# Cross-attention with the context rows on the partitions, ahead of a state-space layer and a mixture of experts

### What is the reference?

```python
def _xattn(text_hidden, vision_tokens, vision_mask, Wq, Wk, Wv, Wo):
    N_HEADS, N_KV_HEADS, HEAD_DIM, GROUPS = 16, 8, 128, 2       # D_TEXT 256, D_VISION 128
    q = (text_hidden @ Wq).reshape(B, T_text, N_HEADS, HEAD_DIM).transpose(0, 2, 1, 3)
    k = (vision_tokens @ Wk).reshape(B, T_vis, N_KV_HEADS, HEAD_DIM).transpose(0, 2, 1, 3)
    v = (vision_tokens @ Wv).reshape(B, T_vis, N_KV_HEADS, HEAD_DIM).transpose(0, 2, 1, 3)
    k, v = jnp.repeat(k, GROUPS, axis=1), jnp.repeat(v, GROUPS, axis=1)
    scores = jnp.einsum('bhtd,bhsd->bhts', q, k) / scale
    scores = jnp.where(vision_mask[:, None, None, :], scores, -jnp.inf)
    attn = jnp.nan_to_num(jax.nn.softmax(scores, axis=-1), nan=0.0)
    out = jnp.einsum('bhts,bhsd->bhtd', attn, v)
    return out.transpose(0, 2, 1, 3).reshape(B, T_text, N_HEADS * HEAD_DIM) @ Wo

x = x + _xattn(_layernorm(x), ctx_1024, mask, Wq, Wk, Wv, Wo)   # x (2, 128, 256), ctx (2, 2048, 128)
x = x + _ssm(_layernorm(x), ...)                                # a state-space layer
x = x + _moe(_layernorm(x), ...)                                # 16 experts, two taken
return x
```

### What does the change do?

The scores now come out transposed: a chunk of 128 context rows is loaded and the 256 query columns of a pair are streamed, so a bank holds two chunks of 128 rows x 256 (both heads). ScalarE copies a bank to SBUF with the scale and the mask as a bias for each partition. VectorE keeps a running maximum over the chunks; the last maximum over partitions is had by two transpositions and one reduction, and two fp32 products with the identity spread its negative over the partitions. VectorE adds it to the scores, ScalarE takes exponentials of four chunks at once, and they are loaded as they are, as the stationary operand of plain fp32 products with the context that has a column of ones behind it (129 columns), so that the sum of the exponentials comes out beside the context. The transpositions of the exponentials and their splitting fall away. The context sums are divided by VectorE, transposed (two for a pair), split and projected as before; the output adds up in one PSUM bank over all pairs, without ScalarE's division and GpSimd's additions. Score banks go round three PSUM banks, and the sums of a pair follow about a pair and a half behind its scores.

Of lines that go, none is shown here: the listing of the kernel before has them.

```diff
+PIECE = 4
+SHIFT_AT, EXP_AT = ((2, 3, 4, 6), (3, 4, 5, 6)), ((3, 4, 5, 7), (4, 5, 6, 7))
+CTX = P + 1
...
+        ctx_one = a_sb("ctx_one", [P, ST, CTX])
+        pen = a_sb("pen", [P, ST])
+        upper = a_sb("upper", [P, 2, 2 * P])
+        top = a_sb("top", [P, 2 * P])
+        below = a_sb("below", [P, 2 * P])
...
+        y_acc = tr_ps[:, 1, 0:D]
+        turned_ps, shift_ps = tr_ps[:, 0, 0:2 * P], tr_ps[:, 0, 2 * P:4 * P]
+        def last_turn(h):
+            return turned_ps[:, 0:P] if h == 0 else pv_ps[:, 0:P]
+        def pv_bank(i):
+            return (pv_ps[:] if i % 2 == 0 else sc_ps[:, 3])[:, 0:2 * CTX].rearrange("p (h e) -> p h e", h=2)
...
+            pool.memset(ctx_one[:, :, P:CTX], 1.0).then_inc(one_ok, 1)
+            for j in range(2, NB):
+                pool.wait_ge(ctxT_in[j], 16)
+                js = slice(j * BANK, (j + 1) * BANK)
...
+            def turn_mask():
+                pe.wait_ge(pick_ok, 1)
+                pe.wait_ge(bias_ok, 1)
+                nc.tensor.matmul(pv_ps[:, 0:ST], bias16[:], pick16[:], start=True, stop=True).then_inc(pen_ps, 1)
...
+            def bank_scores(i, b):
+                bank = NB * 2 * i + b
+                if b == 0:
+                    pe.wait_ge(qk_ok, i + 1)
+                if i == 0:
+                    pe.wait_ge(ctxT_low, b // 2 + 1)
+                if bank >= 3:
+                    pe.wait_ge(copied, bank - 2)
+                for c in range(2):
+                    dst, chunk = sc_ps[:, bank % 3, c * 2 * P:(c + 1) * 2 * P], slice((2 * b + c) * P, (2 * b + c + 1) * P)
+                    last = split_products(dst, ctxT_hi[:, chunk], ctxT_lo[:, chunk], qk_hi[:, i % 2], qk_lo[:, i % 2], True, True)
+                last.then_inc(scores, 1)
+            def turn_top(i):
+                pe.wait_ge(topped, i + 1)
+                if i >= 3:
+                    pe.wait_ge(outT_ok, i - 2)
+                for h in range(2):
+                    last = nc.tensor.transpose(turned_ps[:, h * P:(h + 1) * P], top[:, h * P:(h + 1) * P], ident[:])
+                last.then_inc(top_ps, 1)
+            def spread_top(i):
+                pe.wait_ge(negmax, i + 1)
+                for h in range(2):
+                    last = nc.tensor.matmul(shift_ps[:, h * P:(h + 1) * P], nmax[:, i % 2, h:h + 1].broadcast_to([P, P]), ident[:],
+                                            start=True, stop=True)
+                last.then_inc(spread, 1)
+            summed = [0]
+            def context_sums(chunks):
+                for _ in range(chunks):
+                    i, t = divmod(summed[0], ST)
+                    summed[0] += 1
+                    if t == 0:
+                        if i == 0:
+                            pe.wait_ge(ctx_in, 16)
+                            pe.wait_ge(one_ok, 1)
+                            pe.wait_ge(pen_ok, 1)
+                        if i >= 2:
+                            pe.wait_ge(ctxn_ok, i - 1)
+                    pe.wait_ge(exps, ST * i + t + 1)
+                    for h in range(2):
+                        last = nc.tensor.matmul(pv_bank(i)[:, h], st[i % 3][:, t, h * P:(h + 1) * P], ctx_one[:, t],
+                                                start=(t == 0 and h == 0), stop=(t == ST - 1 and h == 1))
+                    if t == ST - 1:
+                        last.then_inc(pv, 1)
+            def turn_context(s):
+                assert summed[0] >= (s + 1) * ST
+                pe.wait_ge(below_ok, min(s + 2, NKV))
+                for h in range(2):
+                    pe.wait_ge(ctxn_ok, s + 1 + (h if s == LAST else 0))
+                    last = nc.tensor.transpose(last_turn(h) if s == LAST else turned_ps[:, h * P:(h + 1) * P], ctx_n[:, h], ident[:])
+                    if s == LAST:
+                        last.then_inc(ctxn_ps, 1)
+                if s < LAST:
+                    last.then_inc(ctxn_ps, 1)
...
                 pe.wait_ge(v_ok, s + 1)
                 for h in range(2):
                     ts, ws = slice(h * P, (h + 1) * P), slice(P + h * D, P + (h + 1) * D)
+                    last = split_products(y_acc, v_hi[:, ts], v_lo[:, ts], wvo_hi[:, s % 2, ws], wvo_lo[:, s % 2, ws],
+                                          s == 0 and h == 0, False)
                 last.then_inc(y_ps, 1)
...
             def last_out(h):
+                pe.wait_ge(outT_last_ok, h + 1)
                 pe.wait_ge(wvo_fold_ok, 1)
+                nc.tensor.matmul(y_acc, outT[:, h * P:(h + 1) * P], wvo_last[:, h * D:(h + 1) * D],
...
+            def slot(i):
+                for b in range(2 * NB):
+                    bank_scores(i, b)
+                    if i >= 2:
+                        if b == 1 and i >= 3:
+                            project_v(i - 3)
+                        if b == 6:
+                            turn_context(i - 2)
+                        if b == 2:
+                            spread_top(i - 1)
+                        context_sums(1)
+                        if b == 1:
+                            turn_top(i - 1)
+                        context_sums(1)
+                    if i == 1:
+                        if b == 2:
+                            turn_top(0)
+                        if b == 3:
+                            spread_top(0)
+                    if i < LAST:
+                        if b == (1, 3)[i > 0]:
+                            project_q(i + 1)
+                        if b == (3, 4)[i > 0]:
+                            fold_k(i + 1)
+                    if b == 3 and i >= 3:
+                        project_out(i - 3)
                 if i == 1:
...
...
+            turn_mask()
+            for i in range(NKV):
+                slot(i)
+            context_sums(3)
+            project_v(LAST - 2)
+            context_sums(1)
+            turn_top(LAST)
+            context_sums(2)
+            spread_top(LAST)
+            project_out(LAST - 2)
+            context_sums(4)
+            fold_wvo()
+            context_sums(4)
+            turn_context(LAST - 1)
+            context_sums(4)
             project_v(LAST - 1)
+            context_sums(4)
             project_out(LAST - 1)
+            context_sums(4)
+            keep_clock(sc_ps[:, 1], WARM_OUT)
+            turn_context(LAST)
             for h in range(2):
                 last_out(h)
             pe.wait_ge(not_upto_ok, 1)
             nc.tensor.matmul(pv_ps[:, 0:NH * OWN], ident[:], not_upto[:].unsqueeze(1).broadcast_to([P, NH, OWN]), start=True, stop=False)
...
+            def copy_scores(i, b):
+                act.wait_ge(scores, NB * 2 * i + b + 1)
+                if i >= 3 and b == 0:
+                    act.wait_ge(pv, i - 2)
+                for c in range(2):
+                    t = 2 * b + c
+                    last = nc.scalar.activation(st[i % 3][:, t], sc_ps[:, (NB * 2 * i + b) % 3, c * 2 * P:(c + 1) * 2 * P], ACT.Identity,
+                                                bias=pen[:, t:t + 1], scale=SCALE)
+                last.then_inc(copied, 1)
+            def take_below(i):
+                act.wait_ge(spread, i + 1)
+                if i >= 1:
+                    act.wait_ge(shifted, ST * i)
+                nc.scalar.copy(below[:], shift_ps).then_inc(below_ok, 1)
+            def exponentials(i, first, chunks):
+                act.wait_ge(shifted, ST * i + first + chunks)
+                nc.scalar.activation(st[i % 3][:, first:first + chunks], st[i % 3][:, first:first + chunks], ACT.Exp).then_inc(exps, chunks)
             def high_outT(s):
+                act.wait_ge(ctxn_ps, s + 1)
                 if s >= 1:
                     act.wait_ge(v_ps, s)
+                nc.scalar.copy(outT_hi[:], turned_ps).then_inc(outThi_ok, 1)
...
+            for i in range(NKV):
+                for b in range(2 * NB):
+                    if b == (4, 6)[i > 0] and i < LAST:
+                        high_qk(i + 1)
+                    if b == 7 and i >= 2:
                         high_outT(i - 2)
+                    copy_scores(i, b)
+                    if b == 1 and i >= 3:
+                        high_v(i - 3)
+                    if b == (3 if i == 1 else 2) and i >= 1:
+                        take_below(i - 1)
+                    if b == (1, 3)[i > 0] and i < LAST:
                         take_q(i + 1)
+                    if i >= 1 and b in EXP_AT[i == 1]:
+                        exponentials(i - 1, PIECE * EXP_AT[i == 1].index(b), PIECE)
+            high_v(LAST - 2)
...
+            def raise_top(i, b):
+                chunks = st[i % 3][:, 2 * b:2 * b + 2]
+                dve.wait_ge(copied, NB * 2 * i + b + 1)
+                if b == 1:
+                    if i >= 1:
+                        dve.wait_ge(topped, i)
+                    nc.vector.tensor_tensor(upper[:], st[i % 3][:, 0:2], chunks, ALU.max).then_inc(raised, 1)
+                else:
+                    dve.wait_ge(raised, 7 * i + b - 1)
```

(104 more changed lines are left out.)

363 lines of the change are left out of this document (17 added, 346 removed).

### What did one profiled run look like?

How to read it: one execution, slowest core, us unless ns; L and a number is a source line. 1 busy time by engine, 2 the same in 40 slices (tenths; PEclk the granted TensorE clock), 3 DMA queues, 4 the chain that set the end, 5 groups by cost and what they waited for, 6 DMA issues and landing times.

```text
span 178.1 us, 3215 instructions; the slowest of 8 cores (177.1 to 178.1 us)
## 1 busy us (share of the span) xinstructions
PE 172.0 (97%) x1196; PEld 147.0 (83%) x1196; DVE 118.0 (66%) x386; ACT 102.8 (58%) x180; POOL 53.6 (30%) x71
## 2 busy tenths in 40 slices
PE   5999999999999999999999999999999999999992
PEld 5967888979898988898898888988889898996550
DVE  1389995597587576948793868396867356674541
ACT  2266855756565847564847485658557730695630
POOL 2102999052006400830091019003700441141100
PEclk9999999999999999999999999999999999999999
DMA  5998799914000220041004000200020992000000
GB/s 133 196 265 236 266 329 303 307 73 147 0 2 4 52 95 0 2 115 36 0 0 139 12 0 2 77 0 0 2 74 4 315 276 118 4 0 0 4 0 7
DMA packets 5523, 15.99 MB, mean 90 GB/s; under 512 B 772, under 2 KB 1796, under 8 KB 5124
## 3 DMA queue, kind: packets, MB, share of 16 engines
q1 hardware_dynamic: 5332, 15.46, 29.0%
q10 hardware_dynamic: 176, 0.33, 0.5%
HBM read 15.76 MB, written 0.03 MB: 89 GB/s over the span
## 4 chain that ended last, share of the span: by engine, by line
PE 92%; DVE 4%; issue 1%; POOL 1%; ACT 0%; DVEq 0%; POOLq 0%
PE tr_ps L473 16%; PE pv_ps L486 15%; PE sc_ps L457 9%; PE sc_ps L461 8%; PE sc_ps L458 8%; PE pv_ps L492 7%; PE misc_ps L439 4%; PE tr_ps L529 3%; PE sc_ps L486 2%; PE misc_ps L446 2%; PE sc_ps L810 2%; PE sc_ps L696 2%; PE sc_ps L529 1%; PE misc_ps L409 1%; PE misc_ps L408 1%; PE misc_ps L410 1%
## 5 line engine op out<-in xcount | busy, mean ns | idle before, releaser
L834 ACT CAST pt<-tr_ps 128x512 fp32r<-128x512 f32 x64 | 36.7, 588 | 43.7 <-PE tr_ps L473 43.6
L1069 DVE TENSOR_TENSOR pt<-tr_ps,pt 128x512 fp32r<-128x512 f32 x64 | 43.4, 688 | 15.5 <-ACT pt L834 15.5
L1058 DVE CUSTOM_DVE_ANT_0 probs<-sc_ps,pen 128x512 f32<-128x512 f32 x63 | 42.5, 686 | 15.9 <-issue 15.9
L486 PE MATMUL pv_ps<-pt,ctx_hi 128*128 128x512 f32 x112 | 43.8, 417 | 0.0
L473 PE MATMUL tr_ps<-ident,probs 128*128 128x128 f32 x256 | 37.4, 273 | 0.1
L473 PEld LDWEIGHTS tr_ps<-ident,probs 128*128 128x128 f32 x256 | 30.6, 141 | 6.1 <-issue 1.0
L839 ACT ACTIVATE probs<-probs,nmax 128x2048 f32<-128x2048 f32 x16 | 32.2, 2010 | 1.9 <-DVE nmax L1063 1.4
L492 PE MATMUL pv_ps<-pt,ctx_lo 128*128 128x256 f32 x112 | 31.3, 280 | 0.0
L338 POOL TENSOR_TENSOR outT_lo<-outT,outT_hi 128x256 fp32r<-128x256 f32 x7 | 5.1, 730 | 77.6 <-ACT outT_hi L847 77.6
L457 PE MATMUL sc_ps<-ctxT_hi,qk_hi 128*128 128x512 f32 x63 | 28.3, 450 | 0.0
L461 PE MATMUL sc_ps<-ctxT_hi,qk_lo 128*128 128x512 f32 x63 | 24.8, 394 | 0.0
(11 more groups left out here) (235 smaller groups left out, 236.3 us busy)
## 6 DMA issues: line engine op xcount, KB each, us to landing
w_sb<-in_w SPq DMA_DIRECT2D x1, 3072.0 KB, 13.0
w_sb<-in_w SPq DMA_DIRECT2D x1, 2992.0 KB, 21.5
wvo_sb<-in_wvo SPq DMA_DIRECT2D x8, 320.0 KB, 3.6
wqk_sb<-in_wqk SPq DMA_DIRECT2D x7, 320.0 KB, 4.8
win<-in_win_t SPq DMA_DIRECT2D x1, 1288.0 KB, 12.5
ctxT_raw<-in_ctx_t SPq DMA_DIRECT2D x4, 256.0 KB, 7.1
wout<-in_wout_t SPq DMA_DIRECT2D x1, 512.0 KB, 8.4
wqk_sb<-in_wqk ACTq DMA_DIRECT2D x1, 320.0 KB, 3.6
```

The source lines that it names most:

```text
L486: nc.tensor.matmul(pv_bank(s).rearrange("p (z h t) -> p z h t", z=2, h=2)[:, :, heads], ctx_hi[:, t], pt[s % 2][:, t].rearrange("p (z h t) ...
L834: nc.scalar.copy(pt[(m // 2) % 2][:, 4 * g:4 * g + 4, c:c + P], tr_ps[:, g % 2].rearrange("p (s t) -> p s t", s=4)).then_inc(turned_hi, 1)
L1058: nc.vector.tensor_tensor_reduce(probs[:, n % 2, js], score_bank(n, j), pen[:, js], SCALE, -3e38, ALU.add, ALU.max, mx[:, n % 2, j:j + 1]) ...
L1069: nc.vector.tensor_tensor(buf[:, t4, 2 * P + c:3 * P + c], tr_ps[:, g % 2].rearrange("p (s t) -> p s t", s=4), buf[:, t4, c:c + P].bitcast ...
```

### What were the times without the change?

| | before |
|---|---|
| time, median of 3 runs | 180.77 us (180.06 to 181.34) |
| span of the profiled execution (slowest core, 6) | 178.1 us |
| spans of the eight cores | 177.1 to 178.1 us |
| mean granted TensorE clock, dies 0 and 1 | 0.999, 0.999 |
| TensorE busy | 172.0 us (97%), 1196 instructions |
| VectorE busy | 118.0 us (66%) |
| ScalarE busy | 102.8 us (58%) |
| GpSimd busy | 53.6 us (30%) |
| from the first scores to the last sums | 9.79 to 146.65 us |
| chain that ended last | TensorE 92%, VectorE 4% |
| VectorE, low parts of the exponentials, 128x512 each | 64 x 688 ns |

### Did it help?

The kernel now needs 1.7% more time.

The changed kernel took 184.99 us (median of 4 runs, 183.16 to 186.64) against 180.42 us before; the ratio is 1.017 with an interval of 1.012 to 1.023. The ratio is lower than that of the medians, 1.025, because it leaves out the two slower of the four runs (185.93 and 186.64 us), which lie over 1.5% above the fastest. Timed once more on another chip it took 184.71 against 180.18 us, a ratio of 1.025 (1.020 to 1.030). It is slower, by 3 to 4.6 us, where 5 us of gain were forecast and 180.5 us was the upper bound.

What follows compares the result with a forecast made beforehand. TensorE was the engine to watch through the attention, if it stays fed: 180.8 - 7 (six steady pairs) + 1 (first two pairs) + 0.7 (end) = 175.5 us, range 172 to 180.5.

Steps and rivals of the forecast that it cites:

- if TensorE stays fed: Steady attention pairs: TensorE without gaps, net -1.2 us per pair to about 15.8; six pairs give about -7 us.
- VectorE 12.5 us per pair: Steady attention pairs: VectorE's work comes to some 12.5 us, beside about 15.8 for TensorE.
- TensorE's records: Steady pair: 3.4 and 5.6 us removed, 6.9 and 0.9 added, about 15.8 us against 17.03.
- The first two pairs: Start of attention: slot 0 at the pace of ScalarE's copies, about 9.5 us, slot 1 at 12.7.
- +1 us for them: First two pairs: 4 us more than their products, roughly repaid by the work removed there, leaving +1 us.
- The work removed and added: TensorE per pair: 32 transpositions and high/low sums go; 32 plain fp32 products, four transpositions and four spreading records come.
- a plain fp32 record: TensorE's context sums: 32 products of 129 columns, two records each, 64 x 0.108 = 6.9 us per pair.
- ScalarE was no limit: Steady pair: ScalarE's 16 score copies, four exponentials and five small copies take 13.3 us, under 15.8.
- The end of the attention: Ahead of the last projection: a division and a transposition are added, +0.7 us.
- The strongest way to the slower side: Attention: three score banks too few, TensorE stands about 0.5 us in each of four banks, 186 us; slower chance 0.11.

Runs made afterwards that it cites:

- GpSimd thinned: Changed kernel with GpSimd's seven splits of value and output weights and four scalings of the state-space output weights cut to one column each; 179.86 us, ratio to before 0.997.

### Why was the prediction wrong?

**The main cause of the measured outcome.** The new stream of TensorE is shorter, but TensorE isn't fed. VectorE's maxima and shifts take both operands from SBUF, and they and GpSimd's splits of the weights hold each other up: a 128x512 maximum takes 0.69 us alone and 1.41 in the mean beside GpSimd. And the weights of the fourth pair's queries come too late for the new order. On one chip the changed kernel took 184.7 us; with those weights loaded ahead of 3 MB of expert weights 182.6; with GpSimd's splits and scalings cut to one column as well 173.5, against 180.2 before. So 9.0 us hang on GpSimd's work beside VectorE's, 2.1 us on the late load, and without both the kernel is 6.6 us faster than before, near the 5.3 that were forecast. The parts aren't independent: with GpSimd thinned and the load still late it took 179.9 us on another chip (before 180.3), so that the late load alone costs some 6 us once the rest is quick.

**The step that failed** is "if TensorE stays fed", the condition under which a steady pair was to take 15.8 us. The forecast gave VectorE 12.5 us per pair and saw no limit in it. As a sum of undisturbed durations that was well guessed (the 18 instructions add up to 12.4 us with GpSimd thinned), but beside GpSimd's splits they add up to 13.7, and they lie in a chain: bank copied, maximum raised, scores shifted, exponentials taken, next bank copied, in order on two engines. A VectorE operation that is 1.3 us late delays the shift, the exponential behind it on ScalarE and the copies behind that. In the steady part this costs 0.75 us per pair: 16.87 us, and 16.12 as soon as either VectorE's maxima or GpSimd's splits were cut to one column. In the third slot (from the first scores of the third pair to those of the fourth), into which two of GpSimd's splits fall, it was a wait for the maximum of up to 2.3 us, and behind the last scores there was one of 1.4. With GpSimd thinned the first fell to 0.5 us or less, and the second was gone.

The Trainium skill states this, on the page "SBUF — State Buffer", section "SBUF: two separate sides": the ports that VectorE and GpSimd share are an exclusive lock, which a VectorE operation with two SBUF inputs and a GpSimd operation that reads SBUF take in turn for a whole instruction. The trace agrees: a shift, 1.22 us long alone, that began 0.4 us into a GpSimd subtraction ended 1.07 us after that one's end; and over 50 operations of the kernel before with one source in PSUM passed GpSimd's at 0.69 us or less.

**The second miss** is a wait that the forecast did not look for. The load of the fourth pair's query weights was issued at 30 to 32 us before, landed at 35 to 40 and was wanted at 43 to 44. In the first profile of the changed kernel it is issued at 30 to 36 us, behind a split on GpSimd, and lands at 35 to 40 us as before, 1.6 to 3.1 us behind the 3 MB of expert weights that stand ahead of it in the queue. But it is wanted at 37, as the new order comes to that product earlier. The split is not what holds it: with GpSimd thinned it was issued at 27 to 31 us and landed at 36 to 41. On the slowest core of the first profile TensorE stood 3.3 us for it, on that of the second 4.7, and then ran at a granted clock of 0.5, the lower of its two levels, for 3.4 us. The windows of core 5 of the first profile (TensorE's busy time, then further engines; the clock is the third number from the end):

```profile
37.00:40.30 3.30, 0.04 (x1) 0.00 (x0) 2.82 (x3) 0.03 (x1) 0.98 (x1) 1.00 0.57 203
...
42.00:45.00 3.00, 3.00 (x14) 2.81 (x14) 1.32 (x4) 2.52 (x4) 0.56 (x1) 0.50 0.41 131
45.00:50.00 5.00, 5.00 (x46) 5.00 (x44) 3.52 (x5) 3.75 (x9) 0.00 (x0) 1.00 0.13 52
```

Each core meets this differently, and the time is the slowest core's.

**Terms that were mis-sized.** TensorE's records come to 16.12 us per pair, not 15.8: a gain of 0.9 instead of 1.2 us. The first two pairs were quicker than thought (7.5 and 11.4 us on core 0 against 9.5 and 12.7): two copies of 0.48 us follow each other in 0.84 together. The forecast's +1 us for them had the wrong sign once TensorE was fed: with both hindrances removed, the time from the first scores to the last sums on core 0 fell by 8.3 us, of which six steady pairs make 5.6 (six times 0.93). That the 6.6 us gained then lie near the forecast's 5.3 is in part luck: a smaller gain in the steady pairs and a larger one in the first two make up for each other.

**What was right.** The work removed and added was as said, and a plain fp32 record cost 0.112 us against 0.108 forecast. ScalarE was no limit: its instructions add up to 13.7 us per pair against 13.3 forecast, but overlap, so that it was busy for 11.7. The end of the attention, from the last sums to the first residual, grew from 2.2 to 2.9 us, as the forecast's 0.7. The strongest way to the slower side named the late shift of VectorE and TensorE standing for it, but put it down to three score banks being too few and priced it at 186 us; the time was close to that, the cause was the contention on VectorE and a late load.

**What TensorE's own work had to do with it.** Taking half of the sums away (3.6 us per pair) gave only 1.16 us per pair, and 176.1 us in all: with GpSimd's splits in place, TensorE's stream isn't what sets the pace below 15.7 us.

**What stays open.** How the 9.0 us divide between the splits and the scaling of the output weights, which took 1.9 us on core 0 before and 6.3 now, was not tried, nor splitting the weights on another engine or in VectorE's gaps. The stretches of 0.8125 clock on four cores in the first runs did not come back on two other chips, the second time with the same kernel, and the kernel was no faster without them, as there other cores stood longer for the late weights; what brought them on isn't shown. Loading each score weight for 256 columns instead of 512, tried in the kernel before, did not.

### What carries over to other kernels?

When work moves from operands in PSUM to operands in SBUF on VectorE, look at what GpSimd does at that time before adding up busy times: the sum can fit and the chain still be late. When a reordering brings a product forward, look up when its operand's load lands, and what stands ahead of it in the queue; here it was 3 MB for the experts, which come behind the attention, and the load landed when it had before. A busy share of 90% and more for TensorE says little: 0.75 us per pair were lost in pieces of 0.03 to 0.24 us that no list of waits shows, and only the sum of the intervals between starts told them.

### What did the runs show of the hardware?

- VectorE against GpSimd: 128x512 maximum with both operands in SBUF, 0.69 us alone (37 of them) and 1.41 us in the mean when a GpSimd operation of over 0.5 us ran (11), up to 1.98; GpSimd's subtraction of 128x640 took 1.56 us where it began ahead of the maximum, which then took 1.97, and 1.89 where it began 0.47 us before a maximum had ended.
- GpSimd beside VectorE's operations with two SBUF sources: four scalings of 128x256 took 0.49 us each in the kernel before and up to 2.1 in the changed one; cut to one column they took 0.26 us at the least and up to 1.9.
- Splitting score products of 512 columns into two of 256, with the weights loaded twice as often, cost 0.15 to 0.22 us per pair of 17.05 us.
- A granted clock of 0.8125 appeared in the first profile on cores 2 and 3 for the same 15.1 us and on cores 6 and 7 for the same 19.5 us, in stretches in which TensorE was busy for 15.07 of the 15.1 us on core 2 and for 18.2 of the 19.5 on core 6. Where it came again for 15.1 us, at 145 us on cores 2 and 3, the part behind the last sums took 34.0 us, against 32.6 on cores 0, 1, 4 and 5, which were granted 1.0 there. The Trainium skill, "TensorE: Matmul & The Clock Gate", section "Seeing it yourself", tells of a peak-current limiter that grants 13/16 to a whole die. The number agrees; that only two cores of each die showed it does not.
